# Four attention layers on eight cores: the 17 identity products ahead of the last layer's query transposes are dropped

### What is the reference?

```python
# third layer (L2), the end of it
out = out @ Wo + bo
x = out + hidden_state
mu = jnp.mean(x, axis=-1, keepdims=True)
var = jnp.var(x, axis=-1, keepdims=True)
x = (x - mu) * jax.lax.rsqrt(var + EPS) * gamma + beta
# fourth layer (L3), 16 heads of 16, 512 queries, 512 keys
q = jnp.transpose(zt_prev + pos_enc(C, Tq, zt_prev.dtype)[None], (0, 2, 1))
kv = jnp.transpose(za + pos_enc(C, Tk, za.dtype)[None], (0, 2, 1))
q = layer_norm(q, ln_q_g, ln_q_b)
kv = layer_norm(kv, ln_kv_g, ln_kv_b)
Q = split(q @ Wq); K = split(kv @ Wk); V = split(kv @ Wv)
attn = jnp.einsum('bhqd,bhkd->bhqk', Q, K) / math.sqrt(DH)
ctx = jnp.einsum('bhqk,bhkd->bhqd', jax.nn.softmax(attn, axis=-1), V)
y = ctx.transpose(0, 2, 1, 3).reshape(B, Tq, C) @ Wo
r = y + q
h = layer_norm(r, ffn_ln_g, ffn_ln_b)
h = jax.nn.gelu(h @ W1 + b1, approximate=False) @ W2 + b2
out = jnp.transpose(h + r, (0, 2, 1))
```

### What was edited?

The step `3.q 0` no longer issues its 17 identity products, and the helper that issued them is gone. The transposes, their waits and the order of all other steps are the same.

```diff
-        def warm(q, bank, times):
-
-            q.wait_ge("pool.start", "0.start")
-            for _ in range(times):
-                q.e.matmul(PS[:, bank, 0:128], ident[:, :], ident[:, :], start=True, stop=True, skip_group_check=True)
-
...
             elif kind == "3.q":
                 b, = q.banks_read(st)
-                if n == 0:
-                    warm(q, b, 17)
                 q.wait_ge("dve.f3", "2.f3", 1)
                 transposes(q, b, [l2.X[:, c, (2 * n + k) * 128:(2 * n + k) * 128 + 128] for k in range(2) for c in range(2)]
                            ).then_inc(q.sem("pe.turned", st), 1)
```

### What does the profiler show before the change?

How to read it: one execution, slowest core, us unless ns; L and a number is a source line. 1 busy time by engine, 2 the same in 40 slices (tenths; PEclk the granted TensorE clock), 3 DMA queues, 4 the chain that set the end, 5 groups by cost and what they waited for, 6 DMA issues and landing times.

```text
span 438.8 us, 7971 instructions; the slowest of 8 cores (431.3 to 438.8 us)
## 1 busy us (share of the span) xinstructions
PE 408.4 (93%) x3322; PEld 238.8 (54%) x3322; DVE 241.2 (55%) x499; ACT 185.4 (42%) x308; POOL 86.0 (20%) x96
## 2 busy tenths in 40 slices
PE   1899999999999698899999999999889999999997
PEld 0354546455785334458856467665446544555665
DVE  1467767955546459145301045777367778776223
ACT  3113443358321334533304035997513354745534
POOL 3505356268000047920002030000000000000000
PEclk9989999999999579999999999999999999999999
DMA  5891000000295500095001110000000000000001
GB/s 153 205 310 66 4 12 16 11 16 23 80 293 216 193 1 1 1 280 201 0 0 34 39 48 1 1 11 14 14 9 2 0 1 3 13 8 7 7 13 49
DMA packets 17574, 25.85 MB, mean 59 GB/s; under 512 B 3009, under 2 KB 9730, under 8 KB 17410
## 3 DMA queue, kind: packets, MB, share of 16 engines
q1 hardware_dynamic: 15442, 18.46, 13.5%
q0 software_dynamic: 1552, 6.36, 5.0%
q10 hardware_dynamic: 544, 0.52, 0.4%
HBM read 22.97 MB, written 0.52 MB: 54 GB/s over the span
## 4 chain that ended last, share of the span: by engine, by line
PE 82%; DVE 5%; ACT 4%; SPq 3%; DMA 2%; POOL 2%; issue 1%; DVEq 0%; ACTq 0%; POOLq 0%
PE PS L462 25%; PE PS L593 10%; PE PS L635 8%; PE PS L665 7%; PE PS L774 6%; PE PS L467 6%; SPq L1504 3%; PE PS L672 3%; PE PS L693 3%; PE PS L739 2%; PE PS L599 2%; PE PS L583 2%; DMA X<-in_x 2%; DVE NEGMAX L1155 2%; PE PS L625 1%; PE PS L708 1%
## 5 line engine op out<-in xcount | busy, mean ns | idle before, releaser
L939 ACT ACTIVATE P<-PS 128x1024 f32<-128x1024 f32 x64 | 63.0, 1023 | 63.1 <-PE PS L635 63.0
L1155 DVE TENSOR_REDUCE NEGMAX<-PS 128x2 f32<-128x1024 f32 x64 | 75.4, 1217 | 19.7 <-PE PS L593 19.5
L593 PE MATMUL PS<-K,Q 32*128 32x512 f32 x256 | 53.7, 630 | 2.6 <-DVE K L1079 1.0
L635 PE MATMUL PS<-Q,K 32*128 32x256 f32 x512 | 48.9, 404 | 0.9 <-DVE NEGMAX L1155 0.6
L1427 POOL TENSOR_TENSOR S<-P 128x512 f32<-128x512 f32 x30 | 37.4, 1270 | 33.6 <-ACT P L939 31.9
L635 PEld LDWEIGHTS PS<-Q,K 32*128 32x128 f32 x512 | 30.1, 184 | 16.8 <-issue 11.6
L665 PE MATMUL PS<-P,V 128*32 128x256 f32 x512 | 33.2, 384 | 0.5 <-DVE SS L1201 0.4
L1189 DVE RECIPROCAL SS<-PS 128x256 f32<-128x256 f32 x12 | 21.0, 1753 | 19.9 <-PE PS L693 19.9
L593 PEld LDWEIGHTS PS<-K,Q 32*128 32x128 f32 x256 | 17.8, 183 | 20.3 <-issue 7.5
L462 PE MATMUL PS<-YT,w_mlp_w 128*128 128x256 f32 x128 | 28.1, 379 | 0.0
L1434 POOL TENSOR_TENSOR S<-P 128x512 f32<-128x512 f32 x16 | 19.9, 1266 | 40.9 <-ACT P L931 40.9
(11 more groups left out here) (257 smaller groups left out, 613.4 us busy)
## 6 DMA issues: line engine op xcount, KB each, us to landing
w_mlp_w<-in_mlp_w SPq DMA_DIRECT2D x4, 1024.0 KB, 11.7
w_mlp_w2a<-in_mlp_w SPq DMA_DIRECT2D x1, 2048.0 KB, 8.9
w_mlp_w2b<-in_mlp_w SPq DMA_DIRECT2D x1, 2048.0 KB, 11.6
kept_rows<-in_rows POOLq DMA_DIRECT2D x1, 1088.0 KB, 13.2
w_k_w<-in_k_w POOLq DMA_DIRECT2D x1, 1024.0 KB, 11.2
w_v_w<-in_v_w POOLq DMA_DIRECT2D x1, 1024.0 KB, 13.7
w_q_w<-in_q_w POOLq DMA_DIRECT2D x1, 1024.0 KB, 16.0
w_out_w<-in_out_w POOLq DMA_DIRECT2D x1, 1024.0 KB, 18.3
```

The lines of the kernel that those rows point to most:

```text
L593: x = e.matmul(PS[:, b, :], t.Q[32 * head:32 * head + 32, n % 4, qt * 128:qt * 128 + 128], t.K[32 * head:32 * head + 32, n % 4, :], start= ...
L635: x = e.matmul(PS[:, b, 256 * (kt % 2):256 * (kt % 2) + 256], t.K[r, g, kt * 128:kt * 128 + 128], t.Q[r, g, half], start=True, stop=True, ...
L939: e.activation(t.P[i % 4][:, :, head:head + 2, :], PS[:, b0:b1 + 1, :].rearrange("p h (k q) -> p k h q", k=2), ACT.Exp, scale=t.scale).the ...
L1155: x = e.tensor_reduce(NEGMAX[n % 2][:, qt, a + 64 * h:a + 64 * h + 33:32], PS[:, b0:b1 + 1, :], AX.X, ALU.max, negate=True)
```

### How fast was the old version?

| | before |
|---|---|
| time, median of 3 runs | 443.51 us (442.8 to 470.13) |
| the profiled execution's own time | 440.59 us |
| its span, slowest core (core 3) | 438.8 us |
| spans of the eight cores | 431.3 to 438.8 us |
| TensorE busy | 408.4 us (93%) |
| VectorE busy | 241.2 us (55%) |
| ScalarE busy | 185.4 us (42%) |
| GpSimd busy | 86.0 us (20%) |
| chain that ended last, TensorE's share | 82% |

### Faster or slower?

Change in run time: +0.65%.

The kernel after the change took 446.04 us in the median of its undisturbed executions, the kernel before 443.51 and 442.80 us: a ratio of 1.0065, 95% interval 1.0035 to 1.0094. The change makes the kernel about 2.9 us slower. In a second session, on more executions, it took 445.73 us in the median of ten, with a ratio of 1.0069, interval 1.0040 to 1.0098.

What follows compares the result with a forecast made beforehand. The prediction took TensorE to bound the stretch where the change acts. It summed 443.5 - 0.25 + about 5.5 = 448.7 us and predicted 448.5 us, range 443 to 452.

Steps and rivals of the forecast that it cites:

- What the products cost was small: Before layer 3's first transpose: identity products end some 0.25 us after VectorE; dropping them takes 0.25 us off the path.
- The clock falls at the gap: Start of layer 3: TensorE idle for 3.4 us, longer than an earlier 1.22 us, so its clock was expected to fall.
- the term of 5 to 7 us: Start of layer 3: cost of the clock fall, read from core 3 against core 2; about 5.5 us in the sum.

### Why was the prediction wrong on the size, and right on the cause in part?

The main cause of the measured outcome, 2.9 us slower, is TensorE's clock. Dropping the identity products leaves TensorE idle for 3.5 us while VectorE finishes a norm. About when the real work starts, the clock falls from 2.4 to 1.2 GHz, on all eight cores in the profiled execution. About 20 us later comes a second fall, which two cores had before and all have now. It needs the 8 matrix products with a single moving column, which fold a norm's shift into the first feed-forward weights. With these products run over 128 columns and nothing else changed, no core had the second fall, and the kernel without identity products took 441.2 us instead of 445.7 us, and the one with them 440.3 us instead of 443.0 us. So of the 2.7 us between 445.7 and 443.0 us, the gap and its own fall make about 0.8 us (a difference within the noise of two medians; the mean core lost 1.3 us), and the second falls cost about 1.9 us more than they did before.

**What the products cost was small: right, though the gain was smaller still.** The prediction took 0.25 us off the path, because VectorE releases the transposes and not the identity products. Measured from the end of the output product to the first transpose, it was 3.64 us before and 3.53 us after, a gain of 0.11 us. The 0.25 us was the distance from VectorE's end to the first transpose, and the prediction took all of it for the lateness of the identity products; 0.14 us of it is still there without them.

**The clock falls at the gap: right.** It fell on 8 of 8 cores in one trace and on 7 of 8 in another. The prediction argued from a stretch in layer 1 with TensorE busy 1.78 us of 3, where the clock fell, and compared a 3.4 us wait with a single 1.22 us wait there. The comparison of waits was weak: with 9 identity products instead of 17, TensorE waited 1.43 us and no core fell. With 17 products of one column in their place TensorE never waited, and 7 of 8 cores fell. So neither the wait nor the busy share that a trace shows tells by itself whether the clock will hold. The Trainium skill, on the page "TensorE: Matmul & The Clock Gate", Part 1, says that the throttled clock is the default state and that activity releases it. The traces agree that the clock goes with what TensorE does, with granted clocks of 1.00 and 0.50 on either side of each fall; no run here shows the state before any work.

**The step that failed is the term of 5 to 7 us, about 5.5 us in the sum, for one fall.** It was read from a difference of whole spans, 438.8 against 431.8 us, for 17.5 us at the low clock. Those 17.5 us were two falls, of 3.4 and 13.7 us, and a rest at the very end. They cost 7.0 us, or 0.4 us for each microsecond at the low clock, and the prediction put that price on a fall whose length it did not estimate. The fall at the gap lasts 3.4 us on seven of eight cores. By the same rate it costs 1.4 us, and 1.5 us was measured. That alone would have given 443.5 - 0.25 + 1.4 = 444.7 us, too low in its turn. The second fall, in a stretch that the prediction did not look at, was 10.2 us long on five of eight cores and worth about 3.9 us. With both, these five cores took 116.2 to 116.3 us from the end of the output product to their last instruction, against the 110.9 us of a core without a fall, 5.3 to 5.4 us more. That this is nearly the 5.5 us of the sum is luck.

**Nor could a core's loss be added to the median.** The sum, 443.5 - 0.25 + about 5.5 = 448.7 us, took a median that already held part of such losses. The prediction spoke of cores that "already had one fall", meaning the early one in layer 1; it did not see that falls in layer 3 were already there. In the profiled execution before the change two of eight cores had one, and one of them paid 115.8 - 110.9 = 4.9 us for it. It stood in the trace: core 4 had a full clock for the first 20 us of layer 3 and 0.50 for 13.7 us after that. When such falls were taken away, by the products of 128 columns, the kernel with the identity products went from 443.0 to 440.3 us. The launch ends with its slowest core, so its time already held many of these falls. The net of the two terms came out at 2.9 us and not 5.25 us. The range, 443 to 452 us, held 446.0 us.

**What stays open.** It is not shown why the second fall, seen on two of eight cores in the profiled execution before, comes on all of them after the gap. Five traces were taken of kernels whose fold products have one column. In them all 22 cores whose clock fell at the gap, or where one-column products had replaced the identity products, fell again later; of the 18 that had not fallen there, 7 fell later all the same. So the second fall needs no first one, but it came more often behind one. On 7 of 8 cores in one trace of the changed kernel, and on the 7 with both falls in the other, it began 20.48 us after the first. That distance is not peculiar to the gap: in each of these two traces, two cores fell once more, between 306.9 and 311.5 us and still in layer 2, again 20.48 us before the fall at the gap. No run moved the one-column products to another place, and how the first fall brings about the second is not shown.

### What carries over to other kernels?

Before taking out filler work on TensorE, look at the granted clock behind the place on every core, and not only on the slowest: the price of a gap is how much longer the real work behind it then takes, and it can be paid a second time tens of microseconds later. When a loss is read from one core and added to the time of the slowest of eight, ask first whether the slowest core already pays it in the kernel before. Filler need not cover the whole gap: nine of the 17 products kept the clock up at it on all eight cores of the one trace taken, and the kernel with nine took 441.6 us. And where narrow products run on the path, widening them can be nearly free: 128 columns took 2.05 us against 1.95 us for one column here, and were worth 2.7 us.

### What did the runs show of the hardware that was not expected?

17 products of one column over full 128x128 weights took 3.85 us, against 3.96 us for 128 columns. They filled the trace as completely, and the clock fell behind them or among them on 7 of 8 cores. The second falls began 2.4 to 3.7 us after the start of the one-column fold products on all ten cores that had one in the first traces of the kernel before and of the changed one, although TensorE was shown busy ahead of them (4.00 of 4 us on the cores shown here).
